# One transformer block with attention by half heads over shared keys and values

**Profiler page.** One profiled execution on the slowest core, in us unless ns is written; L12 is line 12 of the kernel. 1 busy time (PEld: TensorE's weight loads), 2 busy tenths in 40 slices (PEclk: granted clock), 3 DMA queues, 4 the chain that ended last, 5 costly groups with the idle time before them and its releaser, 6 DMA issues.

```text
span 1022.4 us, 28246 instructions
## 1 busy us (share of the span) xinstructions
PE 845.6 (83%) x9985; PEld 589.7 (58%) x9985; DVE 828.7 (81%) x1523; ACT 641.9 (63%) x1232; POOL 634.7 (62%) x626
## 2 busy tenths in 40 slices
PE   1199963799999999999999999999999988269970
PEld 1188951256556556555655555555565687269970
DVE  6756585699999999999999999999999866625562
ACT  2276742677777777777777677678777753147640
POOL 4840625378778778777877767777786822470614
PEclk9999986899999999999999999999999998569995
DMA  9843211000000000000000000000000000043222
GB/s 255 217 125 88 74 46 26 0 2 2 2 0 1 0 0 0 0 0 1 1 2 1 0 0 0 0 0 0 0 0 1 2 2 2 29 120 102 72 71 56
DMA packets 50771, 33.15 MB, mean 32 GB/s; under 512 B 5096, under 2 KB 48256, under 8 KB 50704
## 3 DMA queue, kind: packets, MB, share of 16 engines
q1 hardware_dynamic: 46608, 23.83, 8.7%
q0 software_dynamic: 4096, 8.40, 2.9%
HBM read 17.79 MB, written 14.42 MB: 32 GB/s over the span
## 4 chain that ended last, share of the span: by engine, by line
PE 62%; DVE 14%; issue 7%; POOL 7%; ACT 6%; DMA 2%; ACTq 0%; POOLq 0%; DVEq 0%; SPq 0%
PE bank L990 8%; PE bank L991 8%; PE bank L1005 8%; PE duo L974 7%; PE bank L1007 4%; PE bank L974 3%; POOL sorted_in L447 3%; PE bank L741 3%; PE bank L743 3%; PE bank L742 3%; ACT work L670 3%; POOL heads L460 3%; PE bank L834 2%; DVE work L1384 2%; DVE work L1365 2%
## 5 line engine op out<-in xcount | busy, mean ns | idle before, releaser
L515 POOL TENSOR_TENSOR work<-work 128x512 f16<-128x512 f32 x221 | 239.2, 1095 | 127.4 <-ACT work L698 127.4
L1374 DVE TENSOR_REDUCE tilemax<-duo 128x1 f32<-128x512 f32 x320 | 206.3, 673 | 10.6 <-PE duo L974 10.6
L698 ACT ACTIVATE work<-bank 128x512 f32<-128x512 f32 x256 | 152.1, 594 | 97.7 <-PE bank L991 96.1
L990 PE MATMUL bank<-work 128*128 128x512 f16 x512 | 194.7, 380 | 15.8 <-DVE work L1384 14.7
L991 PE MATMUL bank<-work 128*128 128x512 f16 x512 | 194.0, 379 | 0.0
L460 POOL DMA_INDIRECT heads<-sorted_out,slot x64 | 65.3, 1021 | 124.5 <-DMA sorted_out<-work 106.3
L1374 DVE TENSOR_REDUCE tilemax<-bank 128x1 f32<-128x512 f32 x192 | 129.5, 674 | 1.6 <-PE bank L974 0.6
L974 PE MATMUL duo<-work 128*128 128x512 f16 x320 | 122.2, 382 | 1.7 <-DVE work L1361 1.7
L515 POOL TENSOR_TENSOR plow<-xl 128x512 f16<-128x512 f32 x95 | 107.1, 1142 | 19.0 <-ACT xl L698 19.0
L1005 PE MATMUL bank<-work 128*128 128x129 f16 x1024 | 114.4, 220 | 0.4 <-ACT acc_sb L687 0.4
L1262 DVE TENSOR_TENSOR work<-work 128x512 f16<-128x512 f32 x92 | 63.3, 691 | 60.6 <-ACT work L593 59.2
(11 more groups left out here) (229 smaller groups left out, 2438.3 us busy)
## 6 DMA issues: line engine op xcount, KB each, us to landing
heads<-sorted_in SPq DMA_DIRECT2D x44, 128.0 KB, 3.0
sorted_out<-work SPq DMA_DIRECT2D x44, 128.0 KB, 1.8
heads<-ffn_w SPq DMA_DIRECT2D x8, 512.0 KB, 7.3
sorted_in<-work SPq DMA_DIRECT2D x24, 128.0 KB, 2.1
x<-attn_z SPq DMA_DIRECT2D x4, 256.0 KB, 4.3
sorted_in<-heads,slot POOLq DMA_INDIRECT x64, 2.2
heads<-sorted_out,slot POOLq DMA_INDIRECT x64, 2.5
y<-x SPq DMA_DIRECT2D x4, 256.0 KB, 2.4
```

What stands on the lines that cost most here:

```text
L515: pool.tensor_tensor(plow[s % RING], prob[s % RING], hi, ALU.subtract).then_inc(plow_pool, 1)
L698: act.activation(prob[s % RING], bank[3 + s % 2][:, :], ACT.Exp, scale=SCALE).then_inc(exp_done, 1)
L990: pe.matmul(bank[3 + s % 2][:, :], k1[i][:, c], q1[i][:, t], start=True, stop=False)
L1374: dve.tensor_reduce(tilemax[i][:, n:n + 1], extra(f)[:, :], AX.X, ALU.max).then_inc(smax_red, 1)
```

**Starting point.**

| what | value |
|---|---|
| median of three runs | 1018.83 us |
| the profiled execution | 1024.12 us, span 1022.4 us |
| TensorE (PE) busy | 845.6 us (83%), 9985 matmuls |
| VectorE (DVE) busy | 828.7 us (81%) |
| ScalarE (ACT) busy | 641.9 us (63%) |
| GpSimd (POOL) busy | 634.7 us (62%) |
| 50 to 150 us, first experts | PE 88.5, DVE 65.5, ACT 66.4, POOL 34.5 us busy |
| 150 to 200 us, to the first head | PE 22.4, DVE 29.8, ACT 17.1, POOL 22.8 us busy |
| 500 to 600 us, five heads | PE 96.1, DVE 96.0, ACT 74.4, POOL 76.5 us busy |
| 900 to 1022 us, second experts | PE 84.7, DVE 57.8, ACT 57.9, POOL 48.8 us busy |

**Task.**

```python
def ffn(x):                              # 8 experts, the 2 best of each token, float32
    logits = x @ gate_w
    top_w, top_idx = top_k(logits, 2);  top_w = softmax(top_w)
    h = gelu(einsum('td,edf->tef', x, w1) + b1)
    return sum over the two picks of top_w * (h @ w2[e] + b2[e])

def attn(z):                             # batch 2, 1024 tokens, width 128, 16 heads of 64
    q = z @ wq @ fcq_w + fcq_b           # wq 128x64, fcq_w 64x1024
    k = z @ wk @ fck_w + fck_b
    v = z @ wv @ fcv_w + fcv_b
    scores = einsum('bihd,bjhd->bhij', q, k) / 8
    out = einsum('bhij,bjhd->bihd', softmax(scores), v)
    return out.reshape(b, n, 1024) @ fco_w + fco_b

x = x + 0.5 * ffn(layernorm(x))
x = x + attn(layernorm(x))
x = x + 0.5 * ffn(layernorm(x))
```

**Patch.** Keys and values are no longer made for each head. Since scores are (u_q Fq_h + bq)(u_k Fk_h + bk)^T, the weights G_h = Fq_h Fk_h^T (64x64 for each head, `g_h`, `g_l`) and the vector Fk_h bq are made once, beside the first expert stage, in float32; the query of a head is u_q G_h + Fk_h bq and its keys are `u[1]`, the same for all 16 heads. The terms with bk are the same for all keys of a query: they enter the maxima alone (`shift`). Values are u_v, split once for each batch (`vv`), and fcv_w is multiplied into fco_w (`out_weights`). A unit is a half head, 512 queries: its 8 steps carry the query product of unit u+3, four tiles of maxima of unit u+2 (each now 128 queries by 1024 keys in two banks, one reduce), and the row of maxima of unit u+1, which goes into its row of `q2` by a DMA of SyncE in place of a masked VectorE write of eight rows. The product with the values is three matmuls of 65, 64 and 65 columns that add into one 65-column sum, where it was 129 and 65 with an add on GpSimd after the head. Values follow the scores by 5 steps. Before the first head, three units (-3, -2, -1) fill the pipeline; all four groups of layer norm are now done before it. Loads of sorted blocks share semaphores two by two.

```diff
-        FILLS = [('q', 0), ('k', 0), ('q', 1), ('m', 0), ('k', 1), ('m', 1), ... ('m', 15), ('r', 0), ('v', 0)]
-        PV_AT = [[-7], [-6, -5], [-4], [-3, -2, -1], [], [0], [], [], [1], [2, 3], [4], [], [5], [6], [], [7, 8]]
-        ACC_STEP, ADD_STEP, NORM_STEP = (4, 5, 13)
-        DVE_SPLITS = (10, 13, 15)
+        UNITS = HALVES * NH
+        TILE_AT, QUERY_AT = (0, 1, 3, 6), 2
+        ASIDE = (4, 7, 10, 13, 16, 19)
+        LAG, ACC_STEP, NORM_STEP = 5, 5, 7
+        QHI_STEP, QLO_STEP = 3, 4
+        DVE_SPLITS = (2, 10, 13)
...
+        def extra(c, k):
+            return duo[(c + k) % 2]                 # duo: two tensors of two banks each
...
@@ SyncE
+            def max_row(u):
+                h, c = divmod(u, HALVES)
+                sp.wait_ge(maxrows_ready, u + 1)
+                sp.dma_start(q2[h % 2][DK:DK + 1, c * TGW:(c + 1) * TGW], maxrows[c][:, :]).then_inc(mrow_in, 16)
@@ GpSimd
-            def add_acc(h):
-                pool.wait_ge(acc_out, h + 1)
-                pool.tensor_tensor(acc_sb[:, :, 0:DK], acc_sb[:, :, 0:DK], acc_sb[:, :, DK + 1:VW], ALU.add).then_inc(acc_sum, 1)
@@ ScalarE, in each unit
+            def query_high(u_, h, c, i, b):
+                hq, iq, half = (h + 1, 1 - i, 1) if c == 0 else (h + 2, i, 0)
+                if there(u_ + 1):
+                    act.wait_ge(maxrows_done, u_ + 2)
+                    wait(act, mrow_in, 16 * u_)
+                    act.activation(maxrows[1 - c][:, :], extra(c, 2)[0:TPG, TGW:TGW + P], ACT.Copy).then_inc(maxrows_ready, 1)
+                if there(u_ + 3):
...
+                    act.wait_ge(q_done, u_ + 4)
+                    act.activation(q1[iq][:, half * TGW:(half + 1) * TGW], extra(c, 2)[:, 0:TGW], ACT.Identity,
+                                   bias=hbias[iq][:, 0:1]).then_inc(q_hi, 1)
@@ TensorE, beside the first expert blocks: transposes of fcq_w, fck_w, fcv_w, then
+                    for k in range(PAIRS):
+                        last = pe.matmul(bank[7][:, k * DK:(k + 1) * DK], of_head(0, 2 * k + c - 3), turned[1][r, k, 0, :],
+                                         start=(k == 0), stop=True, skip_group_check=True)
...
@@ TensorE, in each unit
+            def query(u_, h, c, i, b):
+                hq, half, bq = (h + 1, 1, b[2]) if c == 0 else (h + 2, 0, b[3])
+                dst = extra(c, 2)
+                if there(u_ + 1) or there(u_ + 3):
+                    wait(pe, smax_red, upto(TPG * UNITS, TPG * (u_ + 2) + 1))
+                if there(u_ + 1):
+                    pe.wait_ge(negmax_ready, u_ + 2)
+                    pe.matmul(dst[0:TPG, TGW:TGW + P], negmax[1 - c][:, :], ident16[:, :], start=True, stop=True).then_inc(maxrows_done, 1)
+                if there(u_ + 3):
...
+                    pe.matmul(dst[:, 0:TGW], gh_, uu, start=True, stop=False)
+                    pe.matmul(dst[:, 0:TGW], gl_, uu, start=False, stop=True).then_inc(q_done, 1)
+
+            def tile_scores(u_, h, c, i, b, n):
...
+                for half in range(HALVES):
+                    kk = u[1][:, b[2] * SEQ + half * TGW:b[2] * SEQ + (half + 1) * TGW]
+                    last = pe.matmul(dst[:, half * TGW:(half + 1) * TGW],
+                                     q1[1 - i][:, (c * TPG + n) * P:(c * TPG + n + 1) * P], kk, start=True, stop=True)
+                last.then_inc(smax_done, 1)
...
-                pe.matmul(bank[3 + s % 2][:, :], k1[i][:, c], q1[i][:, t], start=True, stop=False)
-                pe.matmul(bank[3 + s % 2][:, :], k2[i][:, c], q2[i][:, t], start=False, stop=True).then_inc(st_done, 1)
+                pe.matmul(bank[2 + s % 2][:, :], u[1][:, k], q1[i][:, t], start=True, stop=False)
+                pe.matmul(bank[2 + s % 2][:, :], keys_h[:, k], q2[i][:, t], start=False, stop=True).then_inc(st_done, 1)
...
-                    pe.matmul(dst, hi[:, c], vv[i][:, j, 0:VW], start=(j == 0 and blk % 3 == 0), stop=False, skip_group_check=True)
-                    last = pe.matmul(dst[:, 0:DK + 1], plow[s % RING][:, c], vv[i][:, j, 0:DK + 1], start=False,
+                    pe.matmul(dst, hi[:, r], vv[b][:, j, 0:AW], start=(j == 0 and t == 0), stop=False, skip_group_check=True)
+                    pe.matmul(dst[:, 0:DK], hi[:, r], vv[b][:, j, AW:VW], start=False, stop=False, skip_group_check=True)
+                    last = pe.matmul(dst, plow[s % RING][:, r], vv[b][:, j, 0:AW], start=False,
                                      stop=(j == JB - 1), skip_group_check=True)
...
@@ VectorE, in each unit
+            def tile_max(u_, h, c, b, n):
...
+                dve.tensor_reduce(tilemax[c][:, n:n + 1], extra(c, n + n // 2), AX.X, ALU.max).then_inc(smax_red, 1)
+                if n == TPG - 1:
...
+                    dve.tensor_tensor(rowmax[:, :], tilemax[c][:, :], moved, ALU.add).then_inc(rowmax_ready, 1)
+                    dve.wait_ge(rowmax_ready, u_ + 3)
+                    dve.tensor_tensor(negmax[c][:, :], moved, rowmax[:, :], ALU.subtract).then_inc(negmax_ready, 1)
```

More of the change, by code:

```diff
@@ L270, in u_bank, with upto, there @@
         def u_bank(i):
-            return bank[i if i < 6 else (i - 6) % 5]
-        def extra(i):
-            return bank[5 + i % 3]
+            return bank[i % 4]
+        def extra(c, k):
+            return duo[(c + k) % 2]
         def run_heads(eng, head):
-            head(0, 0, 0, first=True)
-            head(1, 1, 0)
+            head(0, 0, (0, 0, 0, 0))
+            head(1, 1, (0, 0, 0, 0))
             for b in range(BATCH):
[L282 to L286, removed]
+                if b > 0:
+                    head(b * H, 0, (b - 1, b, b, b))
+                    head(b * H + 1, 1, (b, b, b, b))
+                with eng.Fori(b * H // 2 + 1, (b + 1) * H // 2 - 1) as p:
+                    head(2 * p, 0, (b, b, b, b))
+                    head(2 * p + 1, 1, (b, b, b, b))
+                head((b + 1) * H - 2, 0, (b, b, b, b + 1))
+                head((b + 1) * H - 1, 1, (b, b, b + 1, b + 1), last=b == BATCH - 1)
+        def upto(most, n):
+            return min(n, most) if isinstance(n, int) else n
+        def there(u):
+            return not isinstance(u, int) or 0 <= u < UNITS
         def column(eng, x_, b):
@@ L500, in _, with head @@
                                obias[:, :].unsqueeze(1).to_broadcast([P, NT, D]), ALU.add).then_inc(xbias_added, 1)
-            def add_acc(h):
-                pool.wait_ge(acc_out, h + 1)
-                pool.tensor_tensor(acc_sb[:, :, 0:DK], acc_sb[:, :, 0:DK], acc_sb[:, :, DK + 1:VW],
-                                   ALU.add).then_inc(acc_sum, 1)
-            def head(h, i, b, first=False, last=False):
+            for g in range(TG):
+                s = slice(g * TGW, (g + 1) * TGW)
+                pool.wait_ge(uh_ready, 2 * g + 2)
+                pool.tensor_copy(keys_h[0:DK, s], u[1][0:DK, s]).then_inc(keys_ready, 1)
+            pool.wait_ge(keys_ready, TG)
+            def head(h, i, b, last=False):
                 for s in range(STEPS):
-                    if s == ADD_STEP and not first:
-                        add_acc(h - 1)
                     if s not in dve_splits(last):
@@ L682, in copy_acc, with v_high @@
-            def copy_acc(h):
-                act.wait_ge(pv_done, STEPS * (h + 1))
-                wait(act, head_ready, h)
-                for b, (lo, hi) in enumerate(((0, 3), (3, 6), (6, 8))):
-                    last = act.activation(acc_sb[:, lo:hi, :],
-                                          bank[b][:, 0:(hi - lo) * VW].rearrange("p (n c) -> p n c", c=VW),
-                                          ACT.Copy)
-                last.then_inc(acc_out, 1)
-            def head(h, i, b, first=False, last=False):
+            def v_high(b):
+                act.wait_ge(v_done, b + 1)
+                act.activation(vv[b][:, :, 0:DK], bank[4 + b].rearrange("p (j d) -> p j d", d=DK), ACT.Copy).then_inc(v_hi, 1)
@@ new lines, in _ @@
+            for b in range(BATCH):
+                for i in range(4):
+                    u_high(4 * b + i)
+                v_high(b)
+            def query_high(u_, h, c, i, b):
[5 more added lines that the diff above has]
+                if there(u_ + 3):
+                    if half == 0:
+                        hx = column(act, hq, b[3])
+                        wait(act, q_lo, HALVES * (hq - 1))
+                        act.activation(hbias[iq][:, :], qbias[:, ds(hx, 1)], ACT.Copy).then_inc(hbias_ready, 1)
+                        act.wait_ge(hbias_ready, hq + 1)
+                    act.wait_ge(q_done, u_ + 4)
+                    act.activation(q1[iq][:, half * TGW:(half + 1) * TGW], extra(c, 2)[:, 0:TGW], ACT.Identity,
+                                   bias=hbias[iq][:, 0:1]).then_inc(q_hi, 1)
@@ L693, in head, with copy_acc @@
+            def copy_acc(u_, c):
+                act.wait_ge(pv_done, STEPS // HALVES * (u_ + 1))
+                wait(act, head_ready, u_ - 1)
+                act.activation(acc_sb[:, c * TPG:(c + 1) * TPG, :],
```

(200 more changed lines are left out.)

510 lines of the change are left out of this document (215 added, 295 removed).

**After the run.** The kernel now needs 6.1% more time.

The changed kernel takes 1080.63 us (median of four runs, 1079.69 to 1083.13) against 1018.98 us of the kernel before in the same session: the ratio is 1.0606, with a 95% interval of 1.0584 to 1.0628. It is 62 us slower.

What follows compares the result with a forecast made beforehand. The prediction took TensorE alone as the bound in the heads, at 17.5 us a head: 1019 - 70 (2.2 us times 32) + 12 given back, about 961 us, 8 in 10 between 943 and 986.

Steps and rivals of the forecast that it cites:

- TensorE's work: In the heads: about 18.4 us a head loses 0.9 us of key and 0.4 us of value products, leaving 17.1 us.
- The head of before: Length of a head before the change, read as 19.8 us from 62 score steps in 76.8 us.
- VectorE's small operations: In each head: a second normalise and four tiny row operations add an estimated 0.8 us to VectorE.
- under 16 was forecast: VectorE's work a head, claimed to fall from about 19 us to under 16 us.
- masked row write: VectorE operation of each head before, priced at 1.13 us, which the change takes away.
- With every row made a unit or more ahead: In the heads: TensorE alone is left as the bound; 17.5 us a head expected, 70 us less over 32.
- The way to slower that was named: Half head's end chain late, TensorE standing 1.4 us in each of 64 units beyond 8.5: 1038 us; slower given 0.03.
- What was given back outside the heads: Float32 transposes and weight products beside the first experts, and a longer lead-in to the first head: 12 us on both.

**Why the prediction was wrong.**

**The main cause.** The changed kernel is slower because, in 61 of the 64 half heads, TensorE waits in front of the query product (its weight load 2.1 us in the mean, 126 us in the heads) for a reduce of VectorE, which waits in VectorE's order behind four operations of the half head before: two row operations of 0.51 and 0.96 us, a reciprocal of 0.17 and the normalise of 1.07 us. With the normalise alone moved behind that reduce, the same instructions took 993.9 us in place of 1080.6, less than the 1020.9 us of the kernel before. The row operations and the normalise are long because they collide with GpSimd: each reads two operands from SBUF and ends only behind the end of GpSimd's running split (a row 0.02 us, a normalise 0.28 us behind it). With GpSimd's splits cut in halves the negative row fell from 0.96 to 0.53 us and the kernel to 1007.4 us; with the row operations given one source they took 0.157 us each and the kernel 979.7 us. With that and the normalise moved it took 968.6 us, and its heads 557.4 us in place of 671.9. Of these 114.5 us the shorter wait (22.0 us of the weight load in place of 126.2) makes 104, and the clock, below, some 13 by an estimate, together a little more than the whole.

The Trainium skill, "SBUF — State Buffer", section "SBUF: two separate sides", says that VectorE and GpSimd share a pair of ports under an exclusive lock, held for a whole instruction, and that an operation of VectorE with two SBUF inputs takes it against a GpSimd operation that reads SBUF. The traces here agree: the row sum ended at 506.53 us where GpSimd's operation ended at 506.52, and reduces, which have one source, kept 0.157 us.

**TensorE's work: right.** The prediction took four key products and the narrow value products off TensorE, gave the third value matmul no price, and expected 17.5 us a head. In the changed kernel the value matmuls of a step lie 0.03 us apart, and once nothing held TensorE back a head took 17.4 us. The head of before was read a little too long: 19.8 us by a count of 62 steps in a stretch, which is no whole number of heads; from the first to the last step it took 619.9 / 32 = 19.4 us. What TensorE's work alone allows is then 62 us (619.9 - 557.4) and not 70. The 968.6 us lie inside the range of 943 to 986 us.

**VectorE's small operations: this step failed.** It read "a second normalise and four tiny row operations, an estimated 0.8 us" a head. They measured, a head: row sums 2 x 0.51, negative rows 2 x 0.96, normalises 2 x 1.07 and reciprocals 2 x 0.17 us, 5.4 us in all, where the kernel before had one normalise of 0.69, one reciprocal of 0.19 and one negative row of 0.17 us: 4.3 us more, not 0.8. The prediction gave no working for the 0.8 us; it is what the operations take beside an idle GpSimd (an estimate from 0.16 us for each row operation, 0.42 for a normalise and 0.17 for a reciprocal: 1.8 us a head, 0.8 more than before). So the term left out the collision. VectorE came to 18.1 us a head (86.41 of 100 us, 21.0 us a head) where under 16 was forecast; with both edits it was 14.7.

The trace of before held the warning. Its masked row write of 8 partitions, priced at 1.13 us, took 0.68 us when GpSimd was idle at its start and 1.57 us when GpSimd had an operation running (13 and 11 of 24 between 300 and 780 us); VectorE's splits into the extra buffers took 0.68 and 1.53 us. From the timelines of VectorE and GpSimd before:

```profile
314.83 0.68 DVE L1384 TENSOR_TENSOR work<-maxrows,tilemask 8x1024 f16<-8x1024 f16 x1
314.88 1.53 POOL L515 TENSOR_TENSOR plow<-xl 128x512 f16<-128x512 f32 x1 [0.63 <-ACT xl L698]
...
334.00 1.04 POOL L515 TENSOR_TENSOR plow<-xl 128x512 f16<-128x512 f32 x1 [0.57 <-ACT xl L698]
334.01 1.58 DVE L1384 TENSOR_TENSOR work<-maxrows,tilemask 8x1024 f16<-8x1024 f16 x1
```

The negative row of before was a reduce with one source, and took 0.17 us with GpSimd running every time. The normalise of before took 0.69 us, as it began with GpSimd idle in 22 of 24 cases, and 0.03 us before the end of GpSimd's operation in the other two.

**"With every row made a unit or more ahead" TensorE would be the only bound: this failed too.** Even with the longer operations VectorE was not full, 86 us of 100, so its sum alone doesn't explain the loss. What counted was the order. The query product takes the banks of the first tile of maxima of the same half head, so it must wait for the reduce of that tile, however far ahead its result is needed. That reduce stands first in its half head, and the change put the row operations and the normalise at the end of the half head before, right in front of it.

**The way to slower that was named** was a late row of maxima, over two row operations, a product, a copy and a DMA, with 1038 us by a stand of 1.4 us in each half head beyond 8.5. The measured stand, 2.0 us (10.5 less 8.5), is near that by luck, for it has another cause. The row operations were indeed in the chain, but no cost of the way behind them shows: no wait of the scores for the DMA shows, and TensorE waited where the row had been ready for 2.4 us (507.54 against 509.96 us, the end of the reduce). That every row is made a unit or more ahead tells when results are needed, and not when their banks come free.

**What was given back outside the heads** was priced at 12 us for the weight products and the lead-in. The lead-in cost 8.7 us by the first turned scores, and the end came 3.6 us nearer, 5 us net. That was not the error.

**The clock** took a smaller part. In the changed kernel the granted clock was 0.97 to 0.98 from 300 to 800 us, where it had been 1.00; in the four kernels with the edits named above it was 1.00 from 500 to 600 us. Between 300 and 800 us of the changed kernel it fell to 1.2 GHz seven times, each time 1.0 to 1.3 us after a matmul had resumed from a wait of 2.0 to 2.1 us; in the heads of the four edited kernels no matmul waited longer than 1.0 us at this place. So it is a consequence of the waits, some 2% of the heads' 672 us, about 13 us by this estimate.

**What to carry to other kernels.**

An operation's price is not in its elements alone: where GpSimd runs back to back, price each two-source SBUF operation of VectorE with the rest of the GpSimd operation that it may meet on top (here 0.96 us in place of 0.16, and 1.57 in place of 0.68), and look in the old trace at how the same form spreads. For a pipeline with few PSUM banks, follow for each product which read frees its bank and what stands in front of that read on its engine; work that nobody waits for, such as a normalise, goes behind the read that somebody waits for.

**What the runs showed of the hardware.**

A wait of TensorE of about 2 us can cost more than itself. The windows view of the changed kernel around one such wait (matmul resumed at 316.44 us after 2.07 us) shows the granted clock (the third column from the right; the first of the others is TensorE's busy time), 2.4 GHz before and 1.2 GHz behind it:

```profile
312.50:315.00 2.50, 1.87 (x25) 0.90 (x21) 2.32 (x4) 1.23 (x3) 2.40 (x3) 1.00 0.00 0
315.00:317.50 2.50, 1.06 (x16) 0.76 (x17) 2.50 (x4) 0.08 (x1) 0.00 (x0) 0.99 0.00 0
317.50:320.00 2.50, 2.50 (x20) 1.25 (x17) 1.32 (x3) 1.31 (x3) 0.80 (x1) 0.50 0.00 0
320.00:322.50 2.50, 2.50 (x31) 1.51 (x30) 1.17 (x2) 1.47 (x3) 1.18 (x2) 0.83 0.00 0
322.50:325.00 2.50, 2.50 (x40) 1.65 (x39) 1.78 (x3) 1.67 (x3) 2.50 (x4) 1.00 0.00 0
```

It doesn't follow each wait: between 300 and 800 us the clock fell behind 7 of 23 waits of 2.0 to 2.1 us and behind none of the shorter ones of 1.0 to 1.2 us; why these seven is not shown.

The wait of a VectorE operation for GpSimd lies inside its busy time and shows as no wait. It depends on the operands: in the kernel before, an operation of 512 columns with both operands in SBUF took 0.68 or 1.53 us as GpSimd was idle or running, and one of the same size with an operand in PSUM 0.69 us in either case (11 and 13 of 24). It goes the other way too: GpSimd's splits that began during the masked row write took 1.53 us in place of 1.04 (13 cases).

And cutting GpSimd's operations in two, which made GpSimd's own work dearer (1.26 us for 1.07), was a gain of 73 us, since it nearly halves what VectorE may have to wait for.
